# Adding the carries to the x halves ahead of the last scatters, and loading src first

### Which function is being tuned?

```python
h = jnp.maximum(_layernorm(x, axis=-1), 0.0)
# layer 0: gather h at src, make one message for each edge, add the messages at dst
Fj = features[src]
...
out = out.at[dst].add(msg)
x = x + layer0(h, edge_weight, edge_attr_3, edge_index, w1, b1, w2, b2)
h = jnp.maximum(_layernorm(x, axis=-1), 0.0)
# layer 1: attention over the edges of each src, sums by src
x = x + layer1(h, edge_index, w, fc_w, fc_b, bias)
```

### What does the change do?

The carry is added ahead of the last chunk's scatters instead of behind all of them, and to the even (x) row of its node; partitions without a carry write to spare rows of their own, of which there are 128 more. The wait for all scatters stays ahead of layer 1's gathers. SP loads src first, ahead of dst; the two sorters' constants are loaded by ACT's queue; the first 14 gathers take their indices straight from the integer tile that was loaded; and the row of ones in `hidden` is written by ACT instead of DVE.

```diff
--- before.py
+++ after.py
@@ -158,7 +158,7 @@
             return ctx.enter_context(nc.semaphore(name))
 
 
-        halves1 = nc.dram_tensor("halves1", [2 * NODES + SLOTS, FEAT], F32).ap()
+        halves1 = nc.dram_tensor("halves1", [2 * NODES + SLOTS + P, FEAT], F32).ap()
         nodes1 = halves1.rearrange("(n two) f -> n (two f)", two=2)
         key_pad = nc.dram_tensor("key_pad", [P * SORT_COLS + 1], F32).ap()
         pay_dram = nc.dram_tensor("pay_dram", [P * SORT_COLS], F32).ap()
@@ -373,7 +373,7 @@
         vsq_done, vnorm, vstd, idx_src_ready = map(sem, ("vsq_done", "vnorm", "vstd", "idx_src_ready"))
         squares0 = sem("squares0")
         guessed, r_guess, r_again = sem("guessed"), sem("r_guess"), sem("r_again")
-        bias_row = sem("bias_row")
+        bias_row, src_in = sem("bias_row"), sem("src_in")
         lower_added = sem("lower_added")
         w2_ready, lweights = sem("w2_ready"), sem("lweights")
         dist_turned, dist_copied, dist_stored = map(sem, ("dist_turned", "dist_copied", "dist_stored"))
@@ -462,27 +462,25 @@
 
         @block.sync
         def _(sp):
-            for tile, a in ((ident[:], eye), (flip[:], flips)):
-                sp.dma_start(tile, a).then_inc(sorters_in, DMA)
-
-            def edge_array(tile, a):
+            def edge_array(tile, a, landed):
 
                 whole = a[0:last_rows].rearrange("(p c) -> p c", c=COLS)
-                sp.dma_start(tile[0:112, :], whole[0:112]).then_inc(ids_in if a is src else edges_in, DMA)
-                sp.dma_start(tile[112:P - 1, :], whole[112:P - 1]).then_inc(ids_in if a is src else edges_in, DMA)
+                sp.dma_start(tile[0:112, :], whole[0:112]).then_inc(landed, DMA)
+                sp.dma_start(tile[112:P - 1, :], whole[112:P - 1]).then_inc(landed, DMA)
                 sp.dma_start(tile[P - 1:P, 0:tail], a[last_rows:EDGES].rearrange("(p c) -> p c", p=1)
-                             ).then_inc(ids_in if a is src else edges_in, DMA)
-
-
+                             ).then_inc(landed, DMA)
+
+
+            sp.wait_ge(prefilled, 1)
+            edge_array(src_i, src, src_in)
             sp.wait_ge(prefilled, 3)
             sp.dma_start(dst_ext_i[0:1, 1:], dst[0:COLS + 1].rearrange("(p c) -> p c", p=1)).then_inc(ids_in, DMA)
             sp.dma_start(dst_ext_i[1:113], windows(dst, COLS - 1, 112)).then_inc(ids_in, DMA)
             sp.dma_start(dst_ext_i[113:P - 1], windows(dst, 113 * COLS - 1, P - 114)).then_inc(ids_in, DMA)
             sp.dma_start(dst_ext_i[P - 1:P, 0:tail + 1], dst[last_rows - 1:EDGES].rearrange("(p c) -> p c", p=1)
                          ).then_inc(ids_in, DMA)
-            edge_array(src_i, src)
             sp.wait_ge(prefilled, 5)
-            edge_array(dist, ew)
+            edge_array(dist, ew, edges_in)
             whole = attr[0:last_rows].rearrange("(p c) o -> p c o", c=COLS)
             sp.dma_start(vec[0:112], whole[0:112]).then_inc(edges_in, DMA)
             sp.dma_start(vec[112:P - 1], whole[112:P - 1]).then_inc(edges_in, DMA)
@@ -546,8 +544,8 @@
 
             for n in range(2):
                 dist_load(n)
-            sp.dma_start(halves1[2 * NODES:2 * NODES + SLOTS].rearrange("(a b) d -> a (b d)", a=784),
-                         x[0:SLOTS].rearrange("(a b) d -> a (b d)", a=784)).then_inc(dumps_in, DMA)
+            sp.dma_start(halves1[2 * NODES:].rearrange("(a b) d -> a (b d)", b=32),
+                         x[0:SLOTS + P].rearrange("(a b) d -> a (b d)", b=32)).then_inc(dumps_in, DMA)
             sp.wait_ge(zeroed, 1)
             pair_load(0)
             for n in range(2, CHUNKS):
@@ -572,6 +570,8 @@
                 sp.dma_start(node_rows(out, m), tile_rows(filled, m)).then_inc(fill_out[m % 2], DMA)
 
             sp.wait_ge(carry_out[0], DMA)
+            for b in range(2):
+                sp.wait_ge(rows_out[b], GATHERED * CHUNKS // 2)
             fill_load(0)
             for m in range(len(TILES)):
                 if m + 1 < len(TILES):
@@ -599,13 +599,14 @@
             pool.wait_ge(prefilled, 6)
             bound = pool.to_reg(NODES - 1)
 
-            def gather_x(c, landed):
-                pool.indirect_dma_start(x_src[:, c], None, x, bass.IndirectOffsetOnAxis(ap=idx_src[:, c:c + 1], axis=0)
+            def gather_x(c, landed, rows_of=idx_src):
+                pool.indirect_dma_start(x_src[:, c], None, x, bass.IndirectOffsetOnAxis(ap=rows_of[:, c:c + 1], axis=0)
                                         ).then_inc(landed, DMA)
 
-            pool.wait_ge(guessed, 1)
+            assert GROUP <= tail
+            pool.wait_ge(src_in, 3 * DMA)
             for c in range(GROUP):
-                gather_x(c, x_in[0])
+                gather_x(c, x_in[0], src_i)
 
             pool.wait_ge(flagged, 1)
             with pool.If(pool.value_load(flag[:], min_val=0, max_val=1) > 0):
@@ -637,6 +638,7 @@
                     gather_x(c, r_again)
 
 
+            pool.wait_ge(guessed, 1)
             for n in range(1, CHUNKS):
                 if n >= 2:
                     pool.wait_ge(x_in[n % 2], GATHERED * (n // 2))
@@ -651,6 +653,10 @@
                 pool.wait_ge(rows_ready, n + 1)
                 if n >= 2:
                     pool.wait_ge(rows_out[n % 2], GATHERED * (n // 2))
+                if n == CHUNKS - 1:
+                    pool.wait_ge(carried, 1)
+                    pool.indirect_dma_start(halves1, bass.IndirectOffsetOnAxis(ap=idx_carry[:, 0:1], axis=0), carry[:],
+                                            None, compute_op=ALU.add).then_inc(carry_out[0], DMA)
                 for c in range(n * GROUP, (n + 1) * GROUP):
                     pool.indirect_dma_start(halves1, bass.IndirectOffsetOnAxis(ap=idx_dst[:, c:c + 1], axis=0),
                                             rows[:, c], None).then_inc(rows_out[n % 2], DMA)
@@ -658,11 +664,6 @@
 
             for b in range(2):
                 pool.wait_ge(rows_out[b], GATHERED * CHUNKS // 2)
-            pool.wait_ge(carried, 1)
-            pool.indirect_dma_start(halves1, bass.IndirectOffsetOnAxis(ap=idx_carry[:, 0:1], axis=0), carry[:],
-                                    None, compute_op=ALU.add).then_inc(carry_out[0], DMA)
-
-
             pool.wait_ge(carry_out[0], DMA)
 
             def gather_l(n, b):
@@ -718,6 +719,11 @@
                     act.activation(spay[:, half], of, ACT.Copy)
                 act.activation(spay[:, 1 - half], of, ACT.Copy).then_inc(copied_to, 1)
 
+            for tile, a in ((ident[:], eye), (flip[:], flips)):
+                act.dma_start(tile, a).then_inc(sorters_in, DMA)
+            act.wait_ge(prep, 1)
+            act.activation(hidden[HIDDEN:HIDDEN + 1].rearrange("p b n -> p (b n)"),
+                           bc(ones32[HIDDEN:HIDDEN + 1, 0], 1, 2 * GROUP * P), ACT.Copy).then_inc(bias_row, 1)
             act.wait_ge(flagged, 1)
             with act.If(act.value_load(flag[:], min_val=0, max_val=1) > 0):
                 for k in range(len(SORT_COPIES)):
@@ -1050,11 +1056,11 @@
 
             st.do(dve.memset(ones32[:], 1.0))
             st.do(dve.memset(chain[:, 0:1], 0.0))
-            dve.memset(hidden[HIDDEN:HIDDEN + 1], 1.0).then_inc(bias_row, 1)
-            dve.wait_ge(ids_in, 7 * DMA)
+            dve.wait_ge(src_in, 3 * DMA)
             dve.tensor_copy(src_f[:], src_i[:]).then_inc(floats, 1)
             dve.wait_ge(floats, 1)
             TS(idx_src[:], src_f[:], float(NODES - 1), None, ALU.min).then_inc(guessed, 1)
+            dve.wait_ge(ids_in, 4 * DMA)
             dve.tensor_copy(dst_ext[:], dst_ext_i[:]).then_inc(floats, 1)
             dve.tensor_copy(dst_f[:], dst_ext_i[:, 1:COLS + 1]).then_inc(floats, 1)
             dve.wait_ge(floats, 3)
@@ -1338,8 +1344,9 @@
             st.link(TT(idx_tmp[:], idx_tmp[:], last[:], ALU.mult))
             STT(idx_dst[:], idx_tmp[:], float(NODES), pos[:], ALU.add, ALU.add).then_inc(idx_ready, 1)
 
-            st.link(TS(picked[:, 1:2], pos[:, 0:1], float(NODES), None, ALU.add))
-            st.link(TS(picked[:, 0:1], dst_f[:, 0:1], 2.0, 1.0, ALU.mult, ALU.add))
+            st.link(TS(picked[:, 1:2], pos[:, 0:1], float(NODES), 1.0 / COLS, ALU.subtract, ALU.mult))
+            st.link(TS(picked[:, 1:2], picked[:, 1:2], float(2 * NODES + SLOTS), None, ALU.add))
+            st.link(TS(picked[:, 0:1], dst_f[:, 0:1], 2.0, None, ALU.mult))
             st.link(TT(picked[:, 0:1], picked[:, 0:1], picked[:, 1:2], ALU.subtract))
             st.do(STT(idx_carry[:, 0:1], picked[:, 0:1], crosses[:, 0:1], picked[:, 1:2], ALU.mult, ALU.add))
             st.do(dve.memset(sums0.mask[:, :, :, 0:1], 0.0))
```

### What did one profiled run look like?

How to read it: one execution, slowest core, us unless ns; L and a number is a source line. 1 busy time by engine, 2 the same in 40 slices (tenths; PEclk the granted TensorE clock), 3 DMA queues, 4 the chain that set the end, 5 groups by cost and what they waited for, 6 DMA issues and landing times.

```text
span 1277.7 us, 10304 instructions
## 1 busy us (share of the span) xinstructions
PE 532.3 (42%) x2732; PEld 448.6 (35%) x2732; DVE 842.2 (66%) x1914; ACT 336.7 (26%) x1192; POOL 957.3 (75%) x994
## 2 busy tenths in 40 slices
PE   0699999999911110004433344444312322130000
PEld 0387878787710100004333344444312222130000
DVE  7889999999978887038888899866442524520000
ACT  2535555555123332002222222222120211200000
POOL 6777677777777777677777777777777777777767
PEclk9999999999965555555555555555555555555555
DMA  5999998110000001225665655521202102010000
GB/s 171 228 242 238 229 250 229 35 36 13 14 13 13 13 13 28 83 50 182 204 204 174 205 197 179 169 81 51 55 18 56 50 20 55 15 42 11 11 11 12
DMA packets 149475, 124.63 MB, mean 98 GB/s; under 512 B 119828, under 2 KB 130773, under 8 KB 143204
## 3 DMA queue, kind: packets, MB, share of 16 engines
q1 hardware_dynamic: 115828, 88.01, 23.4%
q0 software_dynamic: 31568, 22.28, 8.9%
q10 hardware_dynamic: 2016, 13.65, 2.7%
HBM read 65.36 MB, written 62.08 MB: 100 GB/s over the span
## 4 chain that ended last, share of the span: by engine, by line
POOL 45%; issue 15%; DMA 0%; POOLq 0%
POOL arena L674 29%; POOL out_dram L682 15%; POOL halves L655 1%; DMA halves<-carry,idx_carry 0%; POOLq L153 0%; POOL end_state L700 0%; POOL out_dram L704 0%; POOLq L679 0%; POOLq L692 0%; POOLq L686 0%
## 5 line engine op out<-in xcount | busy, mean ns | idle before, releaser
L603 POOL DMA_INDIRECT rows<-in_x_dram,idx_src x196 | 196.9, 1005 | 66.6 <-issue 62.6
L655 POOL DMA_INDIRECT halves<-rows,idx_dst x196 | 194.2, 991 | 61.2 <-issue 60.8
L682 POOL DMA_INDIRECT out_dram<-rows,idx_out x196 | 190.8, 973 | 62.4 <-issue 62.4
L674 POOL DMA_INDIRECT arena<-halves,idx_src x196 | 185.3, 946 | 64.6 <-issue 62.9
L674 POOL DMA_INDIRECT arena<-halves,idx_dst_s x196 | 184.9, 944 | 59.7 <-issue 59.7
L913 PE MATMUL psM<-w2p,arena 65*128 65x384 f32 x392 | 170.7, 522 | 34.0 <-ACT arena L757 17.8
L924 PEld LDWEIGHTS psR<-prods,ident 128*128 128x128 f32 x896 | 125.0, 197 | 38.6 <-DVE prods L1239 4.5
L1446 DVE TENSOR_REDUCE arena<-arena 128x896 f32<-128x1792 f32 x14 | 28.5, 2032 | 159.8 <-DMA arena<-halves,idx_dst_s 159.8
L1004 PE MATMUL psR<-ident,hd 128*128 128x128 f32 x112 | 30.9, 432 | 227.2 <-DVE hd L1503 227.2
L924 PE MATMUL psR<-prods,ident 128*128 128x112 f32 x896 | 123.8, 278 | 0.6 <-DVE prods L1239 0.6
L1004 PEld LDWEIGHTS psR<-ident,hd 128*128 128x128 f32 x112 | 22.7, 240 | 228.7 <-DVE hd L1503 228.7
(11 more groups left out here) (227 smaller groups left out, 1412.3 us busy)
## 6 DMA issues: line engine op xcount, KB each, us to landing
halves<-paired SPq DMA_DIRECT2D x24, 1024.0 KB, 7.0
paired<-halves SPq DMA_DIRECT2D x24, 1024.0 KB, 7.7
states<-hd ACTq DMA_DIRECT2D x14, 952.0 KB, 3.9
paired<-in_x_dram SPq DMA_DIRECT2D x24, 512.0 KB
out_dram<-prods SPq DMA_DIRECT2D x24, 512.0 KB, 3.1
arena<-dist_row SPq DMA_DIRECT2D x14, 448.0 KB, 6.5
rows<-in_x_dram,idx_src POOLq DMA_INDIRECT x196
halves<-in_x_dram SPq DMA_DIRECT2D x1, 3136.0 KB, 14.5
```

The source lines that it names most:

```text
L603: pool.indirect_dma_start(x_src[:, c], None, x, bass.IndirectOffsetOnAxis(ap=idx_src[:, c:c + 1], axis=0)).then_inc(landed, DMA)
L655: pool.indirect_dma_start(halves1, bass.IndirectOffsetOnAxis(ap=idx_dst[:, c:c + 1], axis=0), rows[:, c], None).then_inc(rows_out[n % 2], DMA)
L674: pool.indirect_dma_start(lring[:, b, k * GROUP + t], None, nodes1, bass.IndirectOffsetOnAxis(ap=idx[:, c:c + 1], axis=0)).then_inc(l_in[b ...
L682: pool.indirect_dma_start(out, bass.IndirectOffsetOnAxis(ap=idx_out[:, c:c + 1], axis=0), rows[:, c], None, bounds_check=bound, oob_is_err ...
```

### How long did it take before?

| | |
|---|---|
| time before, median of 3 runs (lowest to highest) | 1283.34 us (1280.85 to 1284.94) |
| profiled execution: its own time, its span | 1279.49 us, 1277.7 us |
| POOL busy | 957.3 us, 75% of the span |
| DVE, PE, ACT busy | 842.2, 532.3, 336.7 us |
| POOL idle as "issue" ahead of L603, L655, L674, L682 | 62.6, 60.8, 122.6, 62.4 us |
| POOL idle ahead of L603, released by DVE idx_src L1057 | 3.9 us, once |
| POOL idle ahead of L662, as "issue" | 1.9 us, once |
| POOL idle ahead of L674, released by the DMA halves<-carry | 1.8 us, once |
| longest idle time of POOL that counts as "issue" | 3.5 us |
| L662, POOL to landing | 3.12 us in the chain of waits |
| L1379, DVE, carry<-psU | starts at 360.7 us |
| L1344, DVE, idx_carry (first column) | starts at 27.0 us |
| L1414, DVE, idx_carry (second column), behind the sort | starts at 511.5 us |
| L1053, DVE memset of 1x3584 | 3.04 us, starts at 1.74 us |

### What did the forecast say?

POOL was taken to bound the kernel from its first gather to its last instruction. Gains of 2.8 us at the start and 1.5 us at the turn, 4.3 us off 1283.34, gave 1279.0 us, range 1276.0 to 1282.0.

### What happened to the run time?

Run time stayed within half a per cent, down by 0.45%.

The changed kernel took 1277.01 us, the median of 8 runs (1275.51 to 1277.41), where the kernel before took 1283.15 us, the median of 8 (1279.78 to 1284.94). The ratio is 0.9955, with a 95% interval from 0.9944 to 0.9967: 5.8 us faster, 4.2 to 7.2 us by the interval. The profiled execution took 1276.92 us, with a span of 1275.1 us.

The account below looks back on a forecast made before the run.

Parts of the forecast that it names:

- POOL bounds the kernel from its first gather to its last instruction: Whole kernel: POOL hardly idles for other engines or DMAs, so a gap closed on it should reach the end in full.
- The start gains 2.8 us: POOL's first gather: src loads issue 2.1 us earlier and POOL starts without DVE, at about 3.5 instead of 6.25 us.
- The turn gains 1.5 us: Last scatter's issue to layer 1's first gather: 3.8 us instead of 5.3, perhaps 1.8 us gained if the carry is cheaper.
- the way to a slower kernel: Scatters behind the carry: the adding DMA slows 14 to 1.61 us each, 9 us more, 1288 us; chance of slower 0.04.
- the rest is the 0.30 us of issue between neighbouring indirect DMAs: POOL's waits across the kernel: beyond hardly any idling for engines or DMAs, only 0.30 us of issue between neighbours.
- two terms: The forecast gain on POOL: 2.8 us at the start plus 1.5 us at the turn, 4.3 us together.

### Why was the prediction right, and what it left out?

The kernel went from 1283.15 to 1277.01 us; 1279.0 us had been forecast, with a range from 1276.0 to 1282.0. The time lies in the range and the direction was right. The forecast gain of 4.3 us was 1.5 to 1.8 us short of the measured 5.8 to 6.1 (by the ratio and by the medians).

**The main cause.** Some 4 of the 6 us come from two gaps that the change closes on GpSimd (POOL). It issues every gather and scatter and hardly waits for anything, so what it stops waiting for reaches the end. With the new start alone (src loaded first and used as it is) the first gather moved from 6.09 to 3.60 us and the kernel gained 4.5 us (2.7 to 6.3). With the carry alone moved, the turn between the layers (from the last scatter's issue to layer 1's first gather) shrank from 5.2 to 1.9 us, the carry cost 1.9 us one chunk earlier, and the kernel gained 1.8 us (0.5 to 3.1). In the traces of before and after the two gaps are worth 2.48 + 1.48 = 3.96 us together. The other 2 us or so are not accounted for by any single place in the traces.

**POOL bounds the kernel from its first gather to its last instruction: right.** Moving the loads of two constants and a 3 us memset to ACT, and starting DVE earlier, made no new wait: behind the one for src, 1.4 us, POOL waits for no engine and no DMA that the profile names, and its idle time is all "issue". The chain of waits of the kernel after (shares of the span by engine, then by line) covers the last 60% of the span, and there it lies on POOL and its issue alone:

```profile
POOL 45%; issue 15%; POOLq 0%
POOL arena L675 29%; POOL out_dram L683 15%; POOL halves L661 1%; POOLq L153 0%; POOL end_state L701 0%; POOL out_dram L705 0%; POOLq L680 0%; POOLq L693 0%
```

**The start gains 2.8 us: right in mechanism, 0.3 us too large.** The loads of src were to issue from 1.05 us, the data to be there at 3.25 us and POOL to start at 3.5 us. They issued from 1.03 us, but the first two issues took longer than before (0.40 and 0.47 us instead of 0.32 and 0.42), the last began at 2.01 us, src could be read at 3.52 us, and POOL started at 3.77 us. So the 0.25 us from the data to POOL was right and the landing came 0.27 us late.

**The turn gains 1.5 us: right.** The trace shows 1.48 us. The wait for the scatters to land remained, 1.90 us. The Trainium skill, "DMA: Bandwidth & Descriptors", section "Anatomy of one DMA — SWDGE (gpsimd) path", says that most of the roughly 2 us of fixed cost is the receipt of the write at the target, so the semaphore comes long after the issue. The trace agrees with the size, 1.90 us from the end of the last issue to the next gather; it does not split it. The carry, issued while 14 scatters still followed, paid no such time of its own: layer 1's first gather waited 1.90 us, no longer than the carry had waited for the same scatters before.

**The adding DMA does not slow those behind it.** It was the way to a slower kernel that had been named, with 9 us. The first scatter behind it took 0.98 us, the usual length being 0.96, and all 14 took 13.4 to 14.5 us in the four traces with the carry ahead of them, against 13.6 to 14.1 in the four without.

**The step that missed: "the rest is the 0.30 us of issue between neighbouring indirect DMAs", so the sum held two terms only.** The waits called issue also hide stalls. Ahead of the 114th gather POOL stands still for a time that differs from trace to trace, 1.68 to 6.41 us in the eight traces of these kernels and their variants. In the first trace of the kernel before that was 3.52 us, already visible as the longest "issue". The executions of before lie 3.7 to 5.2 us apart in four sets of 8 to 23, those of the changed kernel 1.9 and 2.5 us in sets of 8 and 5. A pause of some 15 us in SP's stream of tile copies around that moment, with no work left out, made the kernel before 3.3 us faster by the median (2.3 to 5.0 us by the ratio) and the changed one 1.35 us faster, which is not clear of the scatter. Then the two differed by 4.43 us, close to the two gaps. So the gain beyond the gaps, some 2 us, seems to be time that the kernel before loses to SP's stream and the changed one loses less of.

**What stays open.** That this time sits in the stall is argued, not shown. Both traces of the kernel before are of executions at its lower end, so none shows a typical one; only the kernel with the carry alone moved was caught with a stall of 6.41 us, in an execution 3.7 us above its shortest. The rest of POOL's stream moves too: without the start, the turn, the carry and this stall the spans of the eight traces still lie 3.5 us apart. From the trace of before to that of after the gaps gave 4.0 us and the stall 1.3 us, but single gathers and scatters that took longer gave 2.7 us of it back.

Nor is it known what POOL waits for, or whether it is the earlier start that shortens the stall: with next to no traffic about, it still took 2.56 us in the kernel before and 1.68 us in the changed one. There is a lead. In the two longest stalls POOL stands still while SP issues the store of a tile, for 4.19 us of the 6.41 and for 1.97 us of the 3.52; in the other six the two overlap by 0 to 1.7 us. An earlier start shifts POOL against SP's stream, and may change how often they meet; no run tests that. And the intervals are wide: the interval of the first comparison reaches down to 4.2 us, next to the 4.0 us of the gaps.

### What carries over to other kernels?

When one engine issues back to back from start to end, count each place where it stops: a wait whose data were ready long ago, or a landing that nothing else hides, can be moved into the stream. The time that the engine stood still comes off, less what the moved work costs at its new place. Read the longest "issue" of the waits too, and not their mean only: a single stall there can be as large as the change, and differ from run to run. Where the runs of before lie wider apart than the expected gain, the one profiled execution may not be a typical one; set its own time beside the runs before its rows are summed.

### What did the runs show of the hardware?

POOL stalls at five fixed places of its program in each of the eight traces (the kernel before and after, twice each, and four variants): ahead of the 114th gather, ahead of the 114th scatter, and in layer 1 twice among its gathers and once among its puts (1.92 to 2.04, 1.99 to 2.08, and 2.95 to 2.98 us). All five lie between the first and the second indirect DMA of a chunk. The lines around the 114th scatter in the kernel after:

```profile
409.48 1.04 POOL L661 DMA_INDIRECT halves<-rows,idx_dst  x1 [0.30 <-issue]
412.13 0.96 POOL L661 DMA_INDIRECT halves<-rows,idx_dst  x1 [1.61 <-issue]
```

That one took 1.61 to 1.70 us in all eight traces, with the DMA engines nearly idle (14 GB/s from 405 to 415 us in the kernel before), while the one ahead of the 114th gather varied fourfold. The places do not follow time, since they keep to the same instruction when the kernel starts 2.5 us earlier. The Trainium skill, "Runtime: NRT & Kernel Launch", section "Instruction fetch mechanics", says that each engine fetches its instructions in blocks of 16 KiB through a DMA queue of its own, and that crossing a block is mostly hidden. A fixed place in the program and a length that varies most under DMA traffic would fit such a fetch. The DMA records speak against it. They mark packets of the kind "instruction" in two queues (packets, MB and share; from the page of the kernel after):

```profile
q8 instruction: 22, 0.36, 0.1%
q14 instruction: 41, 0.34, 0.1%
```

By their times in the eight traces, no packet of queue 14 overlaps any of the five stalls, and those of queue 8 overlap the stall ahead of the 114th gather in three of the eight and no other. What POOL waits for there stays open.
